# Attention kernel: the first pair of score matmuls of a step is issued ahead of the first search matmul

### What is the reference?

```
# x: 8 x 256 x 256, ctx: 8 x 1601 x 256, 16 heads of 16; float32
a = layer_norm(ctx, gamma, beta)
Q = heads(x @ Wq.T);  K = heads(a @ Wk.T);  V = heads(a @ Wv.T)
scores = einsum('bhtd,bhsd->bhts', Q, K) * 16 ** -0.5
scores = where(mask, scores, -inf)
out = softmax(scores) @ V
return x + tanh(gate) * (out @ Wo.T)
```

### What does the change do?

The string loses its first letter. A step with three searches goes from search, scores A, search, scores B, search to scores A, search, scores B, search, search. In a step with two, the second search now comes behind scores B. Which rows of the array a search or a half uses stays as it was, and so do all waits and the order on the other engines.

```
-PE_ORDER = "fAfBf"
+PE_ORDER = "AfBf"
...
                     finds = iter(searches(b, k))
                     for what in PE_ORDER + "f" * FINDS:
                         if what in "AB" and exists(b):
                             score(b, k, "AB".index(what))
                         if what == "f":
                             search = next(finds, None)
                             if search is not None:
                                 batch, q, n, at = search
                                 find(batch, b, q, n, at)
```

### Where does the old version spend its time?

One profiled execution on the slowest core, in us unless ns is written; L12 is line 12 of the kernel. 1 busy time (PEld: TensorE's weight loads), 2 busy tenths in 40 slices (PEclk: granted clock), 3 DMA queues, 4 the chain that ended last, 5 costly groups with the idle time before them and its releaser, 6 DMA issues.

```text
span 877.5 us, 20582 instructions
## 1 busy us (share of the span) xinstructions
PE 827.5 (94%) x7773; PEld 548.2 (62%) x7773; DVE 650.2 (74%) x1603; ACT 603.7 (69%) x1142; POOL 382.3 (44%) x406
## 2 busy tenths in 40 slices
PE   4858999999999999999999999999999999999986
PEld 3825666666666666666666666666666666665543
DVE  7746779777887779777887778777987777788600
ACT  4601777777777877777777867787777877776652
POOL 6436440785239630775239531774149530300000
PEclk9855899999999999999999999999999999999965
DMA  4772557046831777056821676064912555160000
GB/s 138 158 104 39 90 139 126 1 68 146 143 50 13 117 156 120 1 82 147 142 36 26 105 163 112 2 95 133 147 31 39 103 79 99 15 102 2 25 1 12
DMA packets 45409, 72.54 MB, mean 83 GB/s; under 512 B 8808, under 2 KB 39032, under 8 KB 45312
## 3 DMA queue, kind: packets, MB, share of 16 engines
q1 hardware_dynamic: 44624, 71.24, 45.7%
q10 hardware_dynamic: 688, 0.00, 0.0%
HBM read 25.52 MB, written 6.34 MB: 36 GB/s over the span
## 4 chain that ended last, share of the span: by engine, by line
PE 71%; POOL 15%; DVE 6%; issue 2%; DMA 2%; SPq 2%; ACT 2%; POOLq 0%; DVEq 0%; ACTq 0%
PE found L631 20%; PE mixed L649 19%; PE sides L358 12%; PE scores L610 10%; POOL audio L368 10%; DVE piece_max L820 3%; PE sides L545 3%; POOL k_parts L1052 3%; PE sides L564 2%; PE sides L589 2%; POOL k_parts L1050 1%; PE sides L577 1%; ACT probs L789 1%; POOL q_rows L1037 1%; DMA q_scratch<-q_parts 1%
## 5 line engine op out<-in xcount | busy, mean ns | idle before, releaser
L820 DVE TENSOR_REDUCE piece_max<-found 128x1 f32<-128x400 f32 (+2 forms) x1024 | 545.1, 566 | 150.1 <-PE found L631 145.1
L789 ACT ACTIVATE probs<-scores 128x512 f32<-128x512 f32 x832 | 452.2, 596 | 163.2 <-PE scores L610 162.0
L631 PE MATMUL found<-k_rows,q_rows 52*128 52x400 f32 (+1 forms) x1024 | 339.0, 400 | 18.0 <-DMA k_rows<-bias_scratch 10.1
L610 PE MATMUL scores<-q_rows,k_rows 52*128 52x256 f32 x1664 | 299.2, 314 | 10.5 <-ACT probs L789 6.8
L631 PEld LDWEIGHTS found<-k_rows,q_rows 52*128 52x128 f32 x1024 | 191.1, 190 | 156.2 <-DVE piece_max L820 95.0
L649 PE MATMUL mixed<-probs,v_rows 128*17 128x256 f32 x3328 | 226.4, 390 | 0.2 <-ACT probs L789 0.2
L610 PEld LDWEIGHTS scores<-q_rows,k_rows 52*128 52x128 f32 x1664 | 205.6, 189 | 26.0 <-ACT probs L789 13.9
L649 PEld LDWEIGHTS mixed<-probs,v_rows 128*17 128x17 f32 x3328 | 77.2, 98 | 79.2 <-issue 22.6
L368 POOL TENSOR_SCALAR audio<-audio,mean_var,rstd 128x256 f32<-128x256 f32 x91 | 110.4, 1226 | 5.6 <-DVE rstd L926 2.5
L1037 POOL CAST q_rows<-neg_rows 3x512 fp32r<-3x512 f32 x62 | 37.7, 608 | 166.4 <-ACT neg_rows L776 164.1
L1021 POOL TENSOR_TENSOR rstd<-var_eps,minus_half 128x13 f32<-128x13 f32 x8 | 19.7, 2457 | 140.7 <-DVE var_eps L910 140.7
(11 more groups left out here) (110 smaller groups left out, 756.3 us busy)
## 6 DMA issues: line engine op xcount, KB each, us to landing
k_rows<-k_parts SPq DMA_DIRECT2D x384, 100.1 KB
audio<-in_ctx SPq DMA_DIRECT2D x24, 512.0 KB, 5.1
q_rows<-q_scratch SPq DMA_DIRECT2D x48, 128.0 KB, 4.3
q_scratch<-q_parts SPq DMA_DIRECT2D x8, 512.0 KB, 7.3
text<-in_x SPq DMA_DIRECT2D x8, 256.0 KB, 2.9
residual<-in_x SPq DMA_DIRECT2D x8, 256.0 KB, 4.0
out_dram<-result SPq DMA_DIRECT2D x8, 256.0 KB, 2.8
k_rows<-bias_scratch SPq DMA_DIRECT2D x64, 13.0 KB
```

The costliest lines, as they stand in the source:

```text
L610: mm = nc.tensor.matmul(scores[:, at % SCORE_BANKS, T * j:T * (j + 1)], k_rows[first:first + ALL_ROWS, 2 * q + j, P * c:P * (c + 1)], q_ro ...
L631: nc.tensor.matmul(found[:, at % FOUND_BANKS, 0:hi - lo], q_rows[first:first + ALL_ROWS, b % 2, pair, P * c:P * (c + 1)], k_rows[first:fir ...
L789: nc.scalar.activation(probs[:, k % PROBS, 2 * T * half:2 * T * (half + 1)], scores[:, at % SCORE_BANKS, :], ACT.Exp)\
L820: nc.vector.tensor_reduce(piece_max[:, q % 2, TC * j + c, piece:piece + 1], found[:, at % FOUND_BANKS, 0:width], AX.X, ALU.max).then_inc(f ...
```

### How fast was the old version?

| | |
|---|---|
| median of three runs | 880.26 us |
| the profiled execution's own time | 879.26 us |
| its span | 877.5 us |
| TensorE matmuls busy | 827.5 us (94%) |
| TensorE weight loads busy | 548.2 us (62%) |
| VectorE busy | 650.2 us (74%) |
| ScalarE busy | 603.7 us (69%) |
| GpSimd busy | 382.3 us (44%) |
| granted TensorE clock, mean | 0.947 of full speed |

### What happened to the run time?

New time over old: 1.004, so close to no change.

The kernel takes 882.29 us with the change against 878.85 us before (medians of 20 runs each, side by side); the ratio is 1.004, with a 95% interval from 1.0022 to 1.0058. So it is slower by 0.4%, about 3.4 us, not by the 21 us that were forecast (901 against 880.26). The profiled execution has a span of 886.5 us; its own time is 888.27 us, the longest of the 20, so its whole span says little beside the 877.5 of before. What can be compared is the steady part, which repeats closely from batch to batch; from 193 to 682 us the granted TensorE clock is 1.00 of full speed in both traces.

The account below looks back on a forecast made before the run. The prediction took TensorE, busy 94% of the span, to bound the kernel. It summed 880.3 + 23 (lost overlap) - 2 (scores issued ahead of waiting searches) = 901 us, with a range of 877 to 928.

Parts of the forecast that it names:

- the overlap of the two row halves: In each of 416 steps the first search issues 0.12 to 0.14 us later, losing overlap with scores: 0.055 us each, 23 us.
- each half keeping its own order: Searches and scores on the two row halves of TensorE: the reason, in the rival, why their overlap isn't harmed.
- its rival: Gaps before searches are real TensorE stalls; score pair fills 0.1 us of some 230: 860 us; faster by over 0.3%: 0.14.
- the gaps ahead of searches: TensorE's gaps before searches lie largely under running mix matmuls, so a score issued ahead gains only 2 us.
- ScalarE isn't the limit: Scores that come earlier help ScalarE, but it is busy only 69% and waits for TensorE.

### Why the size was wrong and the direction right

The forecast was 901 us, the measurement 882.29 us against 878.85 before (ratio 1.004, 1.0022 to 1.0058). "Slower" came true and the range of 877 to 928 us held it, but by luck: the reason was another than the one given, and the size a sixth. A group, below, is the run of a step's four score matmuls (pairs A and B) and its two or three searches, between other work of TensorE; the period of a batch is the time from a point in one batch to the same point in the next.

- **The step that failed: the overlap of the two row halves.** The prediction had the first search issued only once the second score matmul had been, 0.12 to 0.14 us late, the second pair of scores pushed back behind it, and 0.055 us lost in each of 416 steps, 23 us. The trace after shows the search starting 7 ns behind the first score and 0.22 us ahead of the second one, which precedes it in the program. (The 0.12 to 0.14 was a misreading too: the row of three scores merges both halves, and the second score on a half starts 0.22 us behind the first, before and after.) From a group's first matmul to what follows it, steps with two searches went from 617 to 620 ns and steps with three from 797 to 806 (medians). Over all steps that is 28 x 3 + 24 x 9 = 300 ns a batch at most, and most of that came back elsewhere: with the old order restored in one step of 52 the period was within 0.05 us of the kernel before. A harder case shows the same: with scores A and the first search put on one half, scores B, which come behind that search in the program, started ahead of it, 0.01 us into the group, and the group still took 0.62 us. The lengths fit the work that each half has (two scores' matmuls and one or two searches), and no order tried here changed the medians by more than 9 ns. The prediction named each half keeping its own order as a condition of its rival, and should have given it more weight.
- **The main cause of the slowdown, which the prediction missed: a late signal and a collision on VectorE.** An idle VectorE starts the first reduce of a step 0.572 us after the group's start instead of 0.484, because the search's completion reaches it only after that of the second score matmul, which is now ahead in the program (the search is signalled at 548 ns instead of 460). In step 8 of a batch this moves a tiny copy, the first of four short VectorE instructions that split a maximum into bf16 parts, from 0.03 us ahead of a GpSimd copy to 0.06 us behind it. It then takes 0.58 us instead of 0.17, and the next instruction 0.96 instead of 0.16; a later one, which had been caught before, goes free. VectorE's reduces free the PSUM banks of searches, and in the two steps behind, a search waits for such a reduce: their groups take 0.75 us instead of 0.61 and 1.03 instead of 0.80. The batch period grew from 97.80 to 98.29 us. With the old order in step 8 alone it was 97.84 us (878.3 us in all, 1.0002 of before, 0.9986 to 1.0019); with the new order in step 8 alone it was 98.05 us (880.67 us, 1.0024, 0.9996 to 1.0052, unclear by the time alone). With the search moved in front of the second score matmul, and behind the first, the first reduce started at 0.488 us, the period was 97.75 us and the time 878.36 us (1.0005, 0.9981 to 1.0028).
- **Right: the gaps ahead of searches were no stalls.** The prediction read 76.3 us of weight-load waits for VectorE, and 36.8 us put down to issue, as lying largely under running mix matmuls, worth 2 us. After the change these 113 us of gaps before searches had become 6 and the 9 us before scores 125, and the kernel wasn't faster. The rival that took them for stalls, 860 us, fell with that; whether the 2 us were won can't be read from these runs.
- **Right, and without effect: ScalarE isn't the limit.** It waited for scores as long as before, 131.3 us before and 132.4 after between 100 and 800 us. In undisturbed groups with two searches the scores hardly came earlier: pair A was signalled 514 ns into the group instead of 518.
- **Open:** of the 0.45 us a batch that the old order in step 8 alone returned, about 0.35 is found in the five steps behind it. Where the other 0.1 comes from wasn't traced, nor why the same change of step 8 is worth only 0.26 us when all other steps have the old order; in steps 8 to 11 it costs 0.31 us there and 0.37 among new-order steps, so most of the difference lies farther off. And no run moved GpSimd's copy by itself: that the late signal costs time by way of the collision rests on the durations in the traces, and on 51 steps with the late signal and no collision costing only 0.05 us a batch.

### What carries over to other kernels?

Matmuls on different row halves of the array are to be counted half by half: add up the work of each half between two full-array matmuls. In this kernel the order in which the halves were interleaved changed the length of an undisturbed group by 9 ns at most. Order still matters for who is told when: put the matmul that another engine waits for ahead of those of the other half, as its completion was signalled only behind that of what preceded it in the program, 0.09 us later here. And when a step is moved by less than 0.1 us, look at short VectorE instructions that pass just ahead of a GpSimd one; a margin of 0.03 us there decided over 0.45 of the 0.50 us a batch. Then follow the delay back: a reduce that ends late holds the matmul that needs its PSUM bank.

### What did the runs show of the hardware?

- TensorE's records show a matmul passing earlier ones of the other row half: a search 7 ns into the group with a score matmul that precedes it at 223 ns, and, with scores A and the first search on one half, scores B ahead of a search by a third of a microsecond. That group's length of 0.62 us bears it out without trusting single records: had scores B waited for the search at 341 ns, then by the spacing seen elsewhere (two score matmuls and a search behind each other) the mix would have started at about 0.85 us, by estimate. The Trainium skill, "TensorE: Matmul & The Clock Gate", section "The mechanism", has weight loads pulled ahead where row groups don't conflict, which fits the weight loads here (the search's 7 ns behind the first score's, median). It also has matmuls strictly in program order in start and end. For the start this case's trace says otherwise, and the measurement decides. For the end as other engines learn of it, the trace agrees: a search that stands behind both matmuls of scores A is signalled at 548 ns, behind scores A at 514, though its modelled end is at 453. Scores B that passed a search are signalled at 736 ns, behind the search at 693, though their modelled end is at 510. The reduce starts 119 ns (median) after the search's modelled end when a score matmul that ends later precedes the search in the program, and 38 ns after it when none does or when that matmul is put behind it.
- A VectorE copy or subtraction of 128 x 8 elements that takes 0.16 to 0.17 us alone took 0.58 to 0.96 us in the rows shown when it started during a GpSimd instruction, and ended 0.02 to 0.04 us after it. VectorE's reduces, 0.56 to 0.58 us each, ran alongside the same GpSimd instructions unharmed. The Trainium skill, "SBUF — State Buffer", section "Who interferes with whom", has a VectorE copy in a two-port mode fully blocked by a GpSimd instruction that issued first, an operation with two SBUF inputs in contention with GpSimd's reads, and a reduce on trn2 never in contention; the trace agrees, at 0.58 us for the copy and 0.96 us for the subtraction.
